# A deeper weight ring, a zero fill in four pieces, filler products between two halves, and a changed order in the last head pair

### What does this kernel compute?

```python
W = weight * mask[None, :, :]                    # [16, 5000, 128] * [5000, 128]
h = einsum('bg,egp->bep', x, W) + bias           # x [64, 5000] -> h [64, 16, 128]
# attention over the 16 tokens of a sample: 8 heads of 64, causal, no softmax
x = rms_norm(layernorm(h)); q, k, v = split(x @ w_qkv + b_qkv)
a_cum = safe_cumprod(sigmoid(x @ w_a + b_a))     # along the tokens
sim = (q * a_cum) @ (k / max(a_cum, 1e-8)).T     # upper triangle set to 0
h = h + (sim @ v) @ w_out + b_out
# feed forward, one of 8 experts for each token
p = softmax(layernorm(h) @ Ws + bs); e = argmax(p)
h = h + max(p) * (gelu(layernorm(h) @ W1[e] + b1[e]) @ W2[e] + b2[e])
```

### What was edited?

The ring has seven slots. The zero fill goes out in four transfers, after the loads of chunks 23, 26, 29 and 32, each from a tile of 11 rows a partition, so that one partition writes 11 rows in a row (5,808 bytes) and not single rows of 528 bytes; the load of the second biases follows chunk 24. At the seam of the halves TensorE does 5, 1 and 3 filler products whose result nothing reads. In the last head pair the mixing comes ahead of the projection of the other three pairs.

```diff
-NSLOT = 5
+NSLOT = 7
+ZERO_TILES = (REGION_TILES + 1) // 4
+ZERO_AT = (NCH + 3, NCH + 6, NCH + 9, NCH + 12)
+WARM_SEAM = (5, 1, 3)
...
-                if n == NCH + 6:
+                if n in ZERO_AT:
+                    i = ZERO_AT.index(n)
                     sp.wait_ge(const_pool, NCONST)
-                    sp.dma_start(sorted_rows.rearrange("(t p) r -> p t r", p=P),
-                                 zero_row[:].rearrange("p (a r) -> p a r", a=1).broadcast_to([P, REGION_TILES + 1, ROW]))\
-                        .then_inc(zeroed, 16)
+                    sp.dma_start(sorted_rows[i * ZERO_TILES * P:(i + 1) * ZERO_TILES * P, :]
+                                 .rearrange("(p t) r -> p t r", p=P), zero_rows[:]).then_inc(zeroed, 16)
+                if n == NCH + 4:
                     sp.dma_start(b2_bc[:], b2.rearrange(...).broadcast_to([P, NX * D])).then_inc(b2_in, 16)
...
-            link(nc.gpsimd.memset(zero_row[:], 0.0))
+            link(nc.gpsimd.memset(zero_rows[:], 0.0))
...
+                if half == 0:
+                    keep_clock(WARM_SEAM[0])
                 after("start")
+                if half == 0:
+                    keep_clock(WARM_SEAM[1])
...
                 mm.then_inc(xnT_ps, 1)
-                if half:
+                if half == 0:
+                    keep_clock(WARM_SEAM[2])
+                else:
                     ranks(0)
...
                     if hp + 1 < HP:
                         scores(hp + 1)
-                    else:
+                    mix(hp)
+                    if hp + 1 == HP:
                         pe.wait_ge(wout_in, 16)
                         project(range(HP - 1))
-                    mix(hp)
                     after(f"pair{hp}")
```

More of the change, by code:

```diff
@@ L139, in build @@
         part = sb("part", [P, 4])
-        zero_row = sb("zero_row", [P, ROW])
+        zero_rows = sb("zero_rows", [P, ZERO_TILES, ROW])
         hraw = sb("hraw", [P, NU, D])
@@ L487, in _ @@
                                     pattern=[[NX, 3]], channel_multiplier=-1).then_inc(const_pool, 1)
-            link(nc.gpsimd.memset(zero_row[:], 0.0))
-            nc.gpsimd.memset(zero_row[:, D + 3:D + 4].bitcast(I32), NO_TOKEN).then_inc(const_pool, 1)
+            link(nc.gpsimd.memset(zero_rows[:], 0.0))
+            nc.gpsimd.memset(zero_rows[:, :, D + 3:D + 4].bitcast(I32), NO_TOKEN).then_inc(const_pool, 1)
             nc.gpsimd.memset(mean_w[:], 1.0 / D).then_inc(const_pool, 1)
@@ L495, in spread_half @@
                 pool.wait_ge(slot_done, half + 1)
-                pool.wait_ge(zeroed, 16)
+                pool.wait_ge(zeroed, 16 * 4)
                 for t in range(half * NU, (half + 1) * NU):
```

### What did one profiled run look like?

One profiled execution on the slowest core, in us unless ns is written; L12 is line 12 of the kernel. 1 busy time (PEld: TensorE's weight loads), 2 busy tenths in 40 slices (PEclk: granted clock), 3 DMA queues, 4 the chain that ended last, 5 costly groups with the idle time before them and its releaser, 6 DMA issues.

```text
span 235.5 us, 3928 instructions
## 1 busy us (share of the span) xinstructions
PE 190.7 (81%) x1465; PEld 94.6 (40%) x1467; DVE 173.5 (74%) x281; ACT 61.5 (26%) x141; POOL 46.1 (20%) x69
## 2 busy tenths in 40 slices
PE   0186749688876999994999988899998498999980
PEld 0011211122212423342637322433677334899970
DVE  0449599999988997665998887799570774778740
ACT  1000000000002458421111010369721401677740
POOL 7960000000002100000000000168000060166652
PEclk9999976999997699999799999999999859999996
DMA  6899999999999949999999990991100012230000
GB/s 182 326 413 418 421 422 419 399 381 394 394 390 422 418 124 278 273 274 423 366 348 347 331 369 14 339 421 49 50 3 3 0 34 60 70 92 25 14 27 0
DMA packets 18079, 57.30 MB, mean 243 GB/s; under 512 B 2608, under 2 KB 10962, under 8 KB 12812
## 3 DMA queue, kind: packets, MB, share of 16 engines
q1 hardware_dynamic: 16036, 54.85, 63.7%
q0 software_dynamic: 1088, 2.12, 2.8%
q10 hardware_dynamic: 936, 0.08, 0.3%
HBM read 52.47 MB, written 5.02 MB: 244 GB/s over the span
## 4 chain that ended last, share of the span: by engine, by line
PE 51%; DVE 18%; DMA 17%; issue 6%; ACT 2%; POOL 2%; SPq 1%; DVEq 0%; POOLq 0%
PE bank L1010 13%; DVE ring L670 10%; DMA ring<-in_w_main 9%; PE bank L1236 6%; PE bank L1246 5%; PE bank L1071 4%; PE bank L1153 4%; PE bank L1104 3%; PE bank L1168 3%; DMA ring<-in_w_rest 3%; DMA xT<-in_x_t 3%; PE bank L1135 3%; PE bank L1113 3%; PE bank L1088 2%; PE bank L1081 2%
## 5 line engine op out<-in xcount | busy, mean ns | idle before, releaser
L1010 PE MATMUL bank<-ring,xT 128*64 128x512 f32 (+1 forms) x320 | 82.7, 647 | 27.8 <-DVE ring L670 15.6
L670 DVE TENSOR_TENSOR ring<-ring,maskt 128x2048 f32<-128x2048 f32 (+1 forms) x39 | 86.2, 2231 | 15.9 <-DMA ring<-in_w_main 15.8
L1010 PEld LDWEIGHTS bank<-ring,xT 128*64 128x64 f32 (+1 forms) x320 | 21.1, 145 | 81.4 <-DVE ring L670 38.3
L505 POOL DMA_DIRECT2D h_rows<-hraw x4 | 2.4, 608 | 124.8 <-ACT hraw L550 124.8
L516 POOL DMA_INDIRECT out_tower<-kraw,ks x15 | 16.9, 1124 | 20.6 <-DVE kraw L978 12.3
L550 ACT ACTIVATE hraw<-bank 128x512 f32<-128x512 f32 x2 | 1.2, 597 | 72.5 <-DVE stats L674 72.5
L633 ACT ACTIVATE cum<-bank,att 128x128 f32<-128x128 f32 x60 | 17.2, 369 | 8.8 <-PE bank L1236 8.7
L498 POOL DMA_INDIRECT sorted_rows<-rows,slot_i x8 | 11.6, 1452 | 31.9 <-DVE slot_i L756 30.1
L1236 PE MATMUL bank<-gl,att 128*128 128x128 f32 x120 | 16.2, 278 | 1.2 <-ACT gl L623 1.1
L1236 PEld LDWEIGHTS bank<-gl,att 128*128 128x128 f32 x120 | 14.6, 192 | 2.0 <-ACT gl L623 1.7
L1153 PE MATMUL bank<-att,vv_both 128*64 128x64 f32 x256 | 10.0, 236 | 3.0 <-DVE att L875 3.0
(11 more groups left out here) (158 smaller groups left out, 223.2 us busy)
## 6 DMA issues: line engine op xcount, KB each, us to landing
ring<-in_w_main SPq DMA_DIRECT2D x38, 1024.0 KB, 8.8
sorted_rows<-zero_row SPq DMA_DIRECT2D x1, 2904.0 KB, 19.0
ring<-in_w1b SPq DMA_DIRECT2D x1, 2064.0 KB, 8.2
ring<-in_w SPq DMA_DIRECT2D x1, 2048.0 KB, 13.7
maskt<-in_m_main SPq DMA_DIRECT2D x3, 512.0 KB, 12.8
xT<-in_x_t SPq DMA_DIRECT2D x1, 1248.0 KB
ring<-in_w_main SPq DMA_DIRECT2D x2, 512.0 KB
ks<-sorted_rows SPq DMA_DIRECT2D x15, 66.0 KB, 2.0
```

What stands on the lines that cost most here:

```text
L670: nc.vector.tensor_tensor(v[:, r:r + step], v[:, r:r + step], m, ALU.mult).then_inc(masked, 1)
L1010: mm = nc.tensor.matmul(sums(half)[s * B:(s + 1) * B, :], xT[0:k, t, :], v[0:k, i, s * NU:(s + 1) * NU, :], start=(t == GT - 1), stop=(t = ...
```

### What were the times without the change?

| what | value |
|---|---|
| three runs, median | 238.53 us |
| profiled execution, own time / span | 237.19 us / 235.5 us |
| TensorE (PE) busy | 190.7 us, 81% |
| VectorE (DVE) busy | 173.5 us, 74% |
| chain that ended last | PE 51%, DVE 18%, DMA 17%, issue 6% |
| product of the stream, L1010 (x320) | 82.7 us busy, 27.8 us idle before |
| masking of the stream, L670 (x39) | 86.2 us busy, 15.9 us idle before, of which 15.8 us for a weight load |
| zero fill, one transfer | 2904 KB, 19.0 us to landing |

### What happened to the run time?

The kernel now needs 3.2% less time.

Four runs of the changed kernel took 228.85, 229.06, 229.47 and 229.71 us, median 229.26 us, against 238.56 us for the kernel before in four runs of its own; the ratio is 0.9683, with a 95% interval of 0.9637 to 0.9728, about 7.6 us less (6.5 to 8.7). The profiled execution took 229.71 us (span 227.9 us); its span is 7.6 us shorter than before, too.

A forecast was written before the change was run, and what follows sets the result against it. Between 71 and 147 us TensorE was taken as nearly always busy, carrying earlier starts to the stream's end. Savings of 3.8 + 2.5 + 1 = 7.3 us gave 231.2 us, range 228.5 to 234.5.

The forecast's parts named there:

- The stall of 3.8 us: At chunk 27: zero fill plugs transfers, VectorE then TensorE wait; long runs and two more slots save about 3.8 us.
- The 2.5 us of the clock at the seam: At the seam TensorE's low clock slows the gates; filling the gap before gives 2.5 us, clock 0.74 to about 1.
- The 1 us of sooner chunks: In the second half's stream, chunk 20 and the last chunks arrive sooner, giving another 1 us, an estimate.
- The last pair: Mixing the last pair first is worth nothing: first half hides ScalarE's copy already, second half gives the overlap back.
- The case for slower: Four pieces among chunk loads slow reads, fillers delay the seam, clock falls anyway: about 241 us; over 1% slower 0.04.

### Why was the prediction right?

**The time and its direction.** 231.2 us was forecast, in a range of 228.5 to 234.5; measured were 229.26 us, and about 7.6 us less than before by the ratio 0.9683 (0.9637 to 0.9728), where a sum of 7.3 us had been made. That the two lie so close is in part luck. In the profiled executions the stall forecast at 3.8 us gave 3.4, the clock forecast at 2.5 us gave 2.4, the sooner chunks forecast at 1 us gave 2.5, in all 8.3 us at the end of the second half's stream; 0.7 us of it was lost behind that.

**The main cause is the ring of seven slots.** Alone in the kernel before, the two more slots give 229.47 us, ratio 0.9719 (0.9634 to 0.9805), and the second half's stream is used up at 138.56 us, against 146.66 us before and 138.37 us with the whole change. With only the ring put back to five slots the changed kernel takes 234.62 us, ratio 0.9895 (0.9796 to 0.9994), and the stream ends at 142.78 us: the other three parts together are worth 3.9 us of the stream. The 8.1 us of the ring alone come in steps that the timeline shows. These are VectorE's lines for the second half's first chunk (chunk 20, counted from 0), before and with seven slots alone:

```profile
68.85 2.35 DVE L660 TENSOR_TENSOR ring<-ring,maskt 128x1024 f32<-128x1024 f32 x2 [0.84 <-DMA ring<-in_w_rest]
...
67.69 2.35 DVE L660 TENSOR_TENSOR ring<-ring,maskt 128x1024 f32<-128x1024 f32 x2
```

2.2 us are there when the scores of the first head pair are masked: chunk 20 is masked at 67.69 us in place of 68.85, the products of the gates that follow it start 1.3 us sooner and take 5.25 us in place of 6.09. 3.9 us follow at the second pair, where VectorE's wait for chunk 27 falls from 4.45 to 0.55 us. The rest comes behind that, where VectorE waits for no chunk any more.

**The stall of 3.8 us: the place and the size were right, its cure was misread.** The prediction said that the one zero fill of single rows plugs SyncE's queue (the issue behind the fill is held), that VectorE therefore waits for chunk 27 and TensorE for VectorE, and that the long runs and two more slots together take this away; it priced neither of the two alone. With the whole change 4.5 us are won between the first and the second pair, where the wait of 4.45 us stood, and 1.1 us are lost again by the fourth. The step that missed is that the plug itself had to go. With seven slots alone the plug is longer, 21.89 us of one issue in place of 12.51, and VectorE's wait for chunk 27 is 0.55 us. Before, these are SyncE's lines for the fill and for the loads from chunk 27 on; the held issue stands between them:

```profile
85.85 0.43 SPq L398 DMA_DIRECT2D sorted_rows<-zero_row  x1
...
98.87 36.76 SPq L372 DMA_DIRECT2D ring<-in_w_main  x13
```

The fill stands behind the load of chunk 26, which needs a free slot. With five slots that comes at 85.5 us, after the transfers have begun to idle (279 GB/s between 81 and 84 us); with seven it comes by 70.1 us, and the plug runs its course while VectorE and TensorE still have chunks 21 to 26. The four pieces of long runs alone, with five slots, gave a ratio of 0.9955 (0.9908 to 1.0002). In the changed kernel put back to five slots the plug and the wait for chunk 27 are gone, but the ring runs dry later: VectorE waits 3.0 us for chunks between 120 and 128 us. With the one fill of single rows put back into the whole change the kernel took 230.38 us, 1.1 us more, which the intervals do not tell from none; VectorE waited 2.58 us for chunk 27 there, so how well seven slots cover the plug differs from kernel to kernel.

**Issuing early, and the length of a run.** The Trainium skill, "DMA: Bandwidth & Descriptors", section "Rules for kernel authors", advises to issue a transfer early and to wait for it late. The trace agrees: with seven slots alone the loads and the fill go out sooner, the fill at 70.16 us in place of 85.85, and VectorE's wait for chunk 27 went from 4.45 to 0.55 us. The Trainium skill, "DMA: Bandwidth & Descriptors", section "Specifications", puts the least transfer for line rate at 512 bytes. Rows of 528 bytes are above that, and still the transfers moved 227 GB/s between 84 and 99 us with them before the change, and 246 GB/s with the one fill of rows put back into the changed kernel, against 414 GB/s with runs of 5,808 bytes; the DMA engines' busy share in that stretch was 0.94, 1.21 and 1.01, so idle engines do not explain the difference. Here the measurement decides.

**The 2.5 us of the clock at the seam: right.** The prediction said that TensorE runs at a low clock at the seam, where the first half's stream ends and its attention begins, and that filling the gap before the gates gives 2.5 us back. The gates went from 6.09 to 3.70 us and the granted clock of 71 to 84 us from 0.74 to 1.00. With the fillers alone taken out the gates take 6.41 us, the clock is 0.74 again, the stream ends 2.7 us later, and the kernel takes 231.47 us. In every profiled kernel with fillers the gates take 3.70 us, the one put back to five slots among them. The deeper ring had by itself closed half of the gap ahead of chunk 20 (1.34 to 0.69 us), and it might have held the clock alone; it did not. That the ring alone, without fillers, still ended its stream within 0.2 us of the whole change is in part luck: its gates took 5.25 us and not 6.41, and it keeps the old pair order.

**The 1 us of sooner chunks: too small.** The prediction gave 1 us to chunk 20 and the last chunks of the stream arriving sooner. The start of the gates moved by 0.8 us (75.76 to 74.97), and another 1.7 us came between the fourth pair and the end of the stream, where VectorE no longer waits for late chunks. This is the ring's work: with only the ring put back to five slots the gates start at 76.74 us, and from the masked scores of the fourth pair to the end of the stream 25.4 us pass, against 22.8 with seven slots and 24.5 before.

**The last pair: worth nothing in time, as forecast, on a reason that left out a cost.** The prediction said that mixing the last pair ahead of the projection of the other three wins nothing in the first half, as a chunk hides ScalarE's copy of the mixed pair there already. It left out that the projection of the other pairs also filled TensorE's wait for the last masked scores. Mixed first, TensorE waits 0.90 us there, and with the old order put back the stream ends 0.8 us sooner (137.56 against 138.37 us), at a time that does not differ (229.08 and 229.26 us).

**The case for slower** (241 us, if the four pieces slowed the reads and the clock fell anyway) did not come about: 416 and 414 GB/s in the two windows with the pieces among the loads, and a clock of 1.00.

**What is open.** The ring alone and the whole change lie within each other's intervals, so what fillers, long runs and pair order add together on top of the ring is not told from none. The fillers alone in the kernel before were not run. Without fillers the gates took 5.25 us with the ring alone and 6.41 us in the changed kernel, with nearly the same gaps before them; why the clock came back sooner in the first is not shown.

### What carries over to other kernels?

Where a load queue is plugged, ask first how many chunks the consumer holds when the plug begins: two more slots let a plug of 21.89 us pass for 0.55 us of waiting (2.58 us in the changed kernel with the one fill put back), while the plug's removal without them won about 1 us, not clear of none. Undoing each part and doing each part alone give different answers where parts cover for one another. A single part that alone reaches the whole is the cause to name, once the trace shows that it does so on the same path: here 1.2 us of its 8.1 came from gates that ran faster than in the changed kernel without fillers. Before a step is moved ahead of another, look at what the other one was hiding: here 0.90 us of waiting for another engine.

### What did the runs show of the hardware?

The granted clock fell at the seam after small gaps: with idle times of 0.45 to 0.69 us, 0.30 us and 0.78 us ahead of three groups, the clock was 0.53 to 0.72 between 73.5 and 75 us and 0.50, the lower of the two levels, between 75 and 77 us. With nine filler products in those gaps it stayed at 1.00. Before the change it also fell behind TensorE's wait of 2.96 us for the second pair's scores: 0.50 from 111.7 to 113.7 us, and the mixing took 1.97 us in place of 1.15.

An issue can be held longer when it is made sooner: 21.89 and 22.81 us behind the one fill at 70 us, where the transfers still run at 419 and 417 GB/s from 71 to 84 us, and 12.51 us behind the same fill at 86 us, where they had fallen to 279 GB/s from 81 to 84 us. That the loads still under way are the reason was not tested.
